# Readout of a selective scan: half of the token blocks accumulated by ScalarE and GpSimd instead of VectorE

**Profiler page.** The page is one execution under the profiler, slowest core; times in us unless marked ns, Lnnn a source line. Parts: engine busy times, 40 slices in busy tenths (PEclk is TensorE's granted clock), DMA queues, the critical chain, the costliest instruction groups (busy, mean ns, idle before and its releaser), DMA issues.

```text
span 4779.7 us, 86718 instructions
## 1 busy us (share of the span) xinstructions
PE 4062.4 (85%) x24732; PEld 3124.3 (65%) x24732; DVE 4570.1 (96%) x6439; ACT 2605.7 (55%) x4022; POOL 2753.1 (58%) x3986
## 2 busy tenths in 40 slices
PE   4888888888888888888888888888888888888888
PEld 2566666666666666666666666666666666666666
DVE  2999999999999999999999999999999999999999
ACT  3655555555555555555555555555555555555553
POOL 3556656556556566565665565665655655656643
PEclk7999999999999999999999999999999999999999
DMA  1000000000000000000000000000000000000000
GB/s 46 5 10 6 8 8 10 10 6 10 6 10 10 11 6 7 9 10 10 6 10 6 11 10 10 6 8 8 10 10 6 10 6 10 10 11 6 8 3 10
DMA packets 44207, 44.58 MB, mean 9 GB/s; under 512 B 6969, under 2 KB 43330, under 8 KB 43634
## 3 DMA queue, kind: packets, MB, share of 16 engines
q1 hardware_dynamic: 43634, 37.97, 2.5%
HBM read 21.18 MB, written 16.78 MB: 8 GB/s over the span
## 4 chain that ended last, share of the span: by engine, by line
PE 51%; DVE 26%; issue 18%; DVEq 2%; ACT 2%; POOL 1%; SPq 0%; DMA 0%; ACTq 0%; POOLq 0%
PE ps_s L1016 20%; PE ps_x L1120 12%; PE ps_h L1130 11%; DVE h L943 10%; DVE yT L959 8%; PE ps_f L1016 6%; DVE acc L930 4%; ACT dA L749 1%; DVE wide L909 1%; PE ps_f L1074 1%; DVE yT L955 1%; DVE dt L897 1%; PE ps_s L1093 1%; DVEq L943 0%; DVEq L941 0%
## 5 line engine op out<-in xcount | busy, mean ns | idle before, releaser
L943 DVE TENSOR_TENSOR_SCAN h<-dA,state,ps_x 128x512 f32<-128x512 f32 x2048 | 2598.6, 1269 | 111.5 <-PE ps_x L1120 71.7
L591 POOL TENSOR_SCALAR xb<-duT,bc 128x512 f32<-128x512 f32 x2048 | 1407.7, 693 | 1190.1 <-PE ps_x L1120 1179.6
L749 ACT ACTIVATE dA<-dt,A 128x512 f32<-128x512 f32 x2048 | 1421.5, 714 | 438.7 <-DVE h L943 435.4
L1130 PE MATMUL ps_h<-ident,h 128*128 128x128 f32 x8192 | 1277.3, 279 | 291.2 <-DVE h L943 286.2
L959 DVE SCALAR_TENSOR_TENSOR yT<-ps_h,bc,yT 128x512 f32<-128x512 f32 x1920 | 1387.5, 723 | 0.2
L1120 PE MATMUL ps_x<-ident,xb 128*128 128x128 f32 x8192 | 1266.1, 278 | 94.0 <-DVE h L943 84.3
L1120 PEld LDWEIGHTS ps_x<-ident,xb 128*128 128x128 f32 x8192 | 1012.1, 143 | 413.8 <-DVE h L943 166.0
L1130 PEld LDWEIGHTS ps_h<-ident,h 128*128 128x128 f32 x8192 | 952.1, 143 | 405.7 <-DVE h L943 371.7
L1016 PE MATMUL ps_s<-w_exp,xnT 128*128 128x512 f32 x3072 | 978.0, 426 | 177.9 <-DVE acc L930 134.8
L1016 PEld LDWEIGHTS ps_s<-w_exp,xnT 128*128 128x128 f32 x3072 | 499.5, 189 | 454.8 <-DVE acc L930 186.2
L573 POOL TENSOR_TENSOR u<-u,dt 128x512 f32<-128x512 f32 x384 | 490.0, 1276 | 2.0 <-POOL u L567 0.2
(11 more groups left out here) (118 smaller groups left out, 3530.9 us busy)
## 6 DMA issues: line engine op xcount, KB each, us to landing
xin<-in_L_attn_x_dram SPq DMA_DIRECT2D x32, 512.0 KB, 3.8
out_dram<-acc SPq DMA_DIRECT2D x128, 128.0 KB, 1.7
xb<-in_L_attn_in_proj_w_dram SPq DMA_DIRECT2D x1, 1024.0 KB
yT<-in_L_ffn_We_dram SPq DMA_DIRECT2D x1, 1024.0 KB
u<-in_L_ffn_We_dram SPq DMA_DIRECT2D x1, 1024.0 KB
xb<-in_L_attn_fc_w_dram SPq DMA_DIRECT2D x2, 256.0 KB
xb<-n_L_attn_out_proj_w_dram SPq DMA_DIRECT2D x1, 512.0 KB
dA<-in_L_attn_x_proj_w_dram SPq DMA_DIRECT2D x1, 96.0 KB
```

The lines of the kernel that those rows point to most:

```text
L591: pool.tensor_scalar(xb[:, n % 2, t, :], duT[:, ck.part, t, :], bc[:, ck.part, t, R + n:R + n + 1], 1.0, ALU.mult, ALU.mult).then_inc(xb_r ...
L749: act.activation(dA[:, k, :], dt[:, ck.part, k, :], ACT.Exp, scale=A[:, k, n:n + 1]).then_inc(dA_ready, 1)
L943: dve.tensor_tensor_scan(h[:, n % 2, k, :], dA[:, k, :], ps_x[q % 2][:], state[:, slot_before(ck), n, k:k + 1], ALU.mult, ALU.add).then_in ...
L1130: last = pe.transpose(ps_h[t % 2][:, k * P:(k + 1) * P], h[:, n % 2, k, t * P:(t + 1) * P], ident[:])
```

**Starting point.**

| | before |
|---|---|
| median of three runs | 4780.11 us (4779.3 to 4792.73) |
| profiled execution, span | 4779.7 us |
| VectorE busy | 4570.1 us (96%) |
| TensorE busy | 4062.4 us (85%), weight loads 3124.3 us (65%) |
| GpSimd busy | 2753.1 us (58%) |
| ScalarE busy | 2605.7 us (55%) |
| largest wait | GpSimd's scaling by B for TensorE's `turn_x`: 1179.6 us, 383 times |

**Computes.**

```python
u  = silu(conv(xc));  dt = softplus(dt_low @ dt_proj_w.T + dt_proj_b);  A = -exp(A_log)
def step(h, t):
    h   = exp(dt_t[..., None] * A) * h + (dt_t * u_t)[..., None] * B_t[:, None, :]
    y_t = einsum('bdn,bn->bd', h, C_t)          # the readout: y += C[:, n] * h[:, :, n]
    return h, y_t
out = ((y + u * D) * silu(z)) @ out_proj_w.T @ fc2_w.T + fc2_b
return x + out + moe(xn)
```

**Modification.** VectorE keeps the readout of token blocks 0 and 1. For blocks 2 and 3 ScalarE evicts `ps_h`, scaled by C, into a new buffer `hs` (straight into `yT` for state 0), one step after the transposition is written, and GpSimd adds `hs` to `yT` one step later. The semaphore `y_added` becomes three: `y_added_dve`, `h_scaled` and `y_added_pool`; `turn_h` waits for the one that stands for the bank's reader. The transposed dt * u, `duT`, has one buffer instead of one for each of two chunks.

```diff
+Y_DVE = (0, 1)
+Y_POOL = (2, 3)
+Q_Y_SCALE = 1
+Q_Y_ADD = 2
...
-        duT = sb("duT", [P, 2, TB, DI])
+        duT = sb("duT", [P, TB, DI])
+        hs = sb("hs", [P, 2, len(Y_POOL), DI])
...
+            def add_scaled(ck, n, t):
+                j = Y_POOL.index(t)
+                pool.wait_ge(h_scaled, h_scaled_count(ck, n, t))
+                if n > 1:
+                    pool.wait_ge(*y_added_at(ck, n - 1, t))
+                apart(pool, passed)
+                pool.tensor_tensor(yT[:, t, :], yT[:, t, :], hs[:, n % 2, j, :], ALU.add).then_inc(y_added_pool, 1)
...
                         add_expert(ck, q)
+                    add_scaled_behind(ck, q, has_steps, has_back or (has_steps and not (ck.is_int() and ck.index == 0)))
...
-                        if k == 0:
-                            wait(act, xb_ready, f.count(NSTATE * TB, -NSTATE * TB))
-                        act.copy(duT[:, f.part, k, :], bank[:]).then_inc(duT_ready, 1)
+                        wait(act, xb_ready, f.count(NSTATE * TB, k + 1 - TB))
+                        act.copy(duT[:, k, :], bank[:]).then_inc(duT_ready, 1)
...
+            def scale_h(ck, n, t):
+                i = DT * n + t
+                j = Y_POOL.index(t)
+                act.wait_ge(h_filled, ck.count(STEPS, i + 1))
+                scale = bc[:, ck.part, t, R + NSTATE + n:R + NSTATE + n + 1]
+                if n == 0:
+                    if j == 0:
+                        act.wait_ge(bc_ready, ck.count(1, 1))
+                    wait(act, side_filled, side_count(ck, (YG, t)))
+                    act.activation(yT[:, t, :], ps_h[t % 2][:], ACT.Identity, scale=scale).then_inc(h_scaled, 1)
+                else:
+                    if n > 2:
+                        act.wait_ge(*y_added_at(ck, n - 2, t))
+                    act.activation(hs[:, n % 2, j, :], ps_h[t % 2][:], ACT.Identity, scale=scale).then_inc(h_scaled, 1)
...
                     if has_steps:
                         decay(ck, q)
+                    scale_h_behind(ck, q, has_steps, has_back or (has_steps and not (ck.is_int() and ck.index == 0)))
                     if has_front:
                         front(f, q)
...
                         scan(ck, q)
-                    if q >= DT:
+                    if q % DT not in Y_DVE:
+                        pass
+                    elif q >= DT:
                         if has_steps:
                             add_y(ck, q // DT - 1, q % DT)
...
-                wait(pe, y_added, ck.count(STEPS, i - 1))
+                if t >= 2:
+                    pe.wait_ge(*h_taken_at(ck, n, t - 2))
+                elif n > 0:
+                    pe.wait_ge(*h_taken_at(ck, n - 1, t + 2))
```

More of the change, by code:

```diff
@@ L268, in mamba_moe_kernel @@
         h_filled = sem("h_filled")
-        y_added = sem("y_added")
+        y_added_dve = sem("y_added_dve")
+        y_added_pool = sem("y_added_pool")
+        h_scaled = sem("h_scaled")
         gT_ready = sem("gT_ready")
@@ L362, in mamba_moe_kernel, with h_scaled_count, y_added_at, h_taken_at @@
         N_GATE = len(Q_TOP2) + len(Q_SHARE)
+        NY_DVE, NY_POOL = len(Y_DVE), len(Y_POOL)
+        def h_scaled_count(ck, n, t):
+            return ck.count(NSTATE * NY_POOL, NY_POOL * n + Y_POOL.index(t) + 1)
+        def y_added_at(ck, n, t):
+            if t in Y_DVE:
+                return y_added_dve, ck.count(NSTATE * NY_DVE, NY_DVE * n + Y_DVE.index(t) + 1)
+            return y_added_pool, ck.count((NSTATE - 1) * NY_POOL, NY_POOL * (n - 1) + Y_POOL.index(t) + 1)
+        def h_taken_at(ck, n, t):
+            if t in Y_DVE:
+                return y_added_at(ck, n, t)
+            return h_scaled, h_scaled_count(ck, n, t)
         def side_count(ck, job):
@@ L590, in scale_b @@
                     apart(pool, passed)
-                pool.tensor_scalar(xb[:, n % 2, t, :], duT[:, ck.part, t, :], bc[:, ck.part, t, R + n:R + n + 1],
+                pool.tensor_scalar(xb[:, n % 2, t, :], duT[:, t, :], bc[:, ck.part, t, R + n:R + n + 1],
                                    1.0, ALU.mult, ALU.mult).then_inc(xb_ready, 1)
@@ L605, in add_expert, with add_scaled_behind @@
                                            scaled[:, j, :], ALU.add).then_inc(moe_added_pool, 1)
+            def add_scaled(ck, n, t):
[5 more added lines that the diff above has]
+                pool.tensor_tensor(yT[:, t, :], yT[:, t, :], hs[:, n % 2, j, :], ALU.add).then_inc(y_added_pool, 1)
+            def add_scaled_behind(ck, q, has_steps, has_before):
+                at = q - Q_Y_ADD
+                n, t = at // DT, at % DT
+                if t in Y_POOL:
+                    if n > 1:
+                        if has_steps:
+                            add_scaled(ck, n - 1, t)
+                    elif n < 1 and has_before:
+                        add_scaled(ck.step(-1), NSTATE - 1 + n, t)
             def save_state(ck, n):
@@ L716, in front @@
                     bank = take(f, (BC, 0))
-                    wait(act, y_added, f.count(STEPS, -STEPS))
+                    wait(act, y_added_dve, f.count(NSTATE * NY_DVE, -NSTATE * NY_DVE))
                     act.copy(bc[:, f.part, :, :], bank[:, 0:TB * XD].rearrange("p (t x) -> p t x", t=TB)).then_inc(bc_ready, 1)
@@ L749, in decay, with scale_h_behind @@
                 act.activation(dA[:, k, :], dt[:, ck.part, k, :], ACT.Exp, scale=A[:, k, n:n + 1]).then_inc(dA_ready, 1)
+            def scale_h(ck, n, t):
[12 more added lines that the diff above has]
+                    act.activation(hs[:, n % 2, j, :], ps_h[t % 2][:], ACT.Identity, scale=scale).then_inc(h_scaled, 1)
+            def scale_h_behind(ck, q, has_steps, has_before):
+                at = q - Q_Y_SCALE
+                n, t = at // DT, at % DT
+                if t in Y_POOL:
+                    if n > 0:
+                        if has_steps:
+                            scale_h(ck, n - 1, t)
+                    elif has_before:
+                        scale_h(ck.step(-1), NSTATE - 1 + n, t)
             def scale_expert(ck, q):
@@ L955, in add_y @@
                     dve.tensor_scalar(yT[:, t, :], ps_h[t % 2][:], bc[:, ck.part, t, R + NSTATE:R + NSTATE + 1],
-                                      None, ALU.mult).then_inc(y_added, 1)
+                                      None, ALU.mult).then_inc(y_added_dve, 1)
                 else:
-                    dve.wait_ge(y_added, ck.count(STEPS, i - TB + 1))
+                    dve.wait_ge(*y_added_at(ck, n - 1, t))
                     dve.scalar_tensor_tensor(yT[:, t, :], ps_h[t % 2][:],
                                              bc[:, ck.part, t, R + NSTATE + n:R + NSTATE + n + 1],
-                                             yT[:, t, :], ALU.mult, ALU.add).then_inc(y_added, 1)
+                                             yT[:, t, :], ALU.mult, ALU.add).then_inc(y_added_dve, 1)
             def steps(ck, has_back=True, has_front=True, has_norm=True, has_steps=True):
@@ L1090, in fill_side @@
                 elif kind == YG:
-                    pe.wait_ge(y_added, b.count(STEPS, STEPS - TB + k + 1))
+                    pe.wait_ge(*y_added_at(b, NSTATE - 1, k))
                     for i in range(DT):
@@ L1127, in turn_h @@
                     pe.wait_ge(scan_done, ck.count(STEPS, DT * (n + 1)))
-                wait(pe, y_added, ck.count(STEPS, i - 1))
+                if t >= 2:
+                    pe.wait_ge(*h_taken_at(ck, n, t - 2))
+                elif n > 0:
+                    pe.wait_ge(*h_taken_at(ck, n - 1, t + 2))
+                elif not (ck.is_int() and ck.index == 0):
+                    pe.wait_ge(*h_taken_at(ck.step(-1), NSTATE - 1, t + 2))
                 for k in range(DT):
```

**Predicted.** VectorE was taken to bound the kernel where the change acts; 4.8 us saved per chunk, 154 us over 32 chunks, gave about 4,626 us. With about a third of the gain given back: 4,680 us, range 4,570 to 4,830.

**Effect.** The edit cost 4.5% of the run time.

| | before | after |
|---|---|---|
| median of four runs | 4786.42 us | 5003.05 us (4997.26 to 5005.68) |
| ratio, 95% interval | | 1.0447 [1.0428, 1.0466] |
| profiled execution, span | 4779.7 us | 5003.8 us |
| VectorE busy | 4570.1 us (96%) | 4276.8 us (85%) |
| GpSimd busy | 2753.1 us (58%) | 3980.5 us (80%) |

A forecast was written before the change was run, and what follows sets the result against it.

The forecast's parts named there:

- a stretch lasts as long as its busiest engine is busy: In each of five parts of a chunk, the time is the largest of TensorE's, VectorE's and GpSimd's busy times after the change.
- the convolution: Second part of the chunk, four states: GpSimd 30.8 + 10.2 = 41.0 us, longer than the 36.8 of before.
- the sum: The five parts of a chunk added up: 142.4 us instead of 147.2, 4.8 us per chunk, 154 us over 32 chunks.
- The third stretch: Third part of the chunk, two states: VectorE sets the time, 15.5 us instead of 18.4.
- a third of the gain: About this much given back because a PSUM bank comes free by ScalarE, which stands behind its own waits.
- The first three states: First part of the chunk: VectorE sets the time, 23.3 us instead of 27.6.
- the way to the other side: GpSimd's overload, +4.2 us per chunk, paid in full, other parts at old lengths: about 4,915 us; chance of slower 0.21.

**Why the prediction was wrong.**

- **Main cause.** GpSimd's additions cost 474 us, and the rest of the change, VectorE's relief with ScalarE's eviction, brings 260 us. With the change complete but GpSimd's additions left out, the kernel took 4529.05 us, against 4788.65 us for the kernel before in the same session and 5003.05 us with them. Two idle additions per state on GpSimd, put into the kernel before, gave 5015.34 us, as much as the whole change.

- **The step that failed: a stretch lasts as long as its busiest engine is busy.** A chunk goes through 16 states of the scan, and the prediction took, in each of five stretches of states, the longest of three engines' busy times as the time. That made a chunk 4.8 us shorter, of which it gave back a third; measured, a chunk is 7.7 us longer. The rule failed on both sides. In the convolution, states 4 to 7, it had GpSimd at 41.0 us in place of a stretch of 36.8 us, a loss of 4.2 us. Measured, these states went from 35.5 to 43.1 us, a loss of 7.6 us, and without the additions they take 31.8 us, so the additions cost 11.3 us there. On the side of the gain, the same rule without GpSimd's additions makes a chunk about 131 us (23.3, 32.7, 15.5, 36.2 and 23.3) instead of 147.2, a gain of some 520 us in all; measured, the kernel without them gained 260 us.

- **Load, and a stall that no busy time shows.** In one chunk GpSimd was busy 37.5 of the 42.7 us of the convolution's four states. That alone is about 6 us more than the 31.4 us of the same stretch without additions, and this part is load. In the other 5.2 us GpSimd stood idle, which no engine's busy time accounts for. 3.8 of them lie in the state behind the stall that the next point tells of: GpSimd was busy 6.29 of its 10.10 us, and TensorE, at a granted clock of 0.79, all of it. In the mean that state took 10.0 us, and 7.2 us without the additions, where the clock was 1.00.

- **What the sum left out: small operations of VectorE shut out by GpSimd.** While GpSimd's instructions follow each other without a gap, a small VectorE operation between SBUF tensors can be kept out over many of them. A copy of 128x3 elements, 0.16 us in the median before, took 6.5 us over seven GpSimd instructions in nearly every chunk, and ended 0.02 to 0.03 us after GpSimd's first gap began. The scans behind it waited, then TensorE, and then GpSimd. With pauses put into GpSimd's stream behind each small operation, the kernel took 4917.73 us instead of 5003.05, with all work where it was. So 85 us of the loss came back with the gaps. How the rest of the 474 us divides between load, shutting out and TensorE's clock stays open, because the pauses cost GpSimd 224 us in its two largest new waits alone. It stays open too why some operations got in between two GpSimd instructions without a gap, as a multiplication of 128x32 elements did after 2.2 us in nearly every chunk of the changed kernel.

- **It is not the copy.** With that copy on ScalarE the kernel took 5029.57 us, no less: a 128x32 multiplication was then shut out for 10.0 us. The first theory after the result, that the copy itself was the cause, fell with that.

- **The third stretch and ScalarE.** The prediction had states 8 and 9 fall by 2.9 us (18.4 to 15.5) by VectorE's relief. They rose by 3.2 us, from 17.3 to 20.5. This is the largest single miss of the sum, 6.1 us per chunk, against 3.4 us in the convolution. GpSimd's additions are 1.5 us of it: without them the two states took 19.0 us. About 2 us are ScalarE's: held in order behind each eviction, it comes too late with the decay factors around the two places in a chunk where it computes Silu. The scans waited 172.1 us for them, against 3.1 us in the kernel before. Written two steps earlier, the factors brought the two states from 19.0 to 17.1 us, but saved only 50 us in the kernel without additions (4479.46 against 4529.05) and 23 us in the changed kernel, as later states grew. The prediction foresaw that a bank would come free only by ScalarE, behind its own waits, and gave a third of the gain for it. Why VectorE's relief brings nothing below 17.1 us in these states was not taken apart.

- **What was right.** The readout costs VectorE 724 ns and GpSimd's addition 1304 ns (723 and 1276 were taken). The first three states fell by 3.8 us, from 26.3 to 22.5 (4.3 us foreseen). The range's upper end, 4,830 us, and the way to the other side, 4,915 us, were both too low. That way had the overload of GpSimd in the convolution paid in full and the other stretches unchanged. With the measured 7.6 us in place of 4.2 it gives about 5,023 us, close to the 5003.05 measured. That is partly luck: the other stretches did not stay as they were, but a gain of 3.8 us in the first and losses in the later ones nearly cancel.

- **How the stretches were read.** The stretches of the chunk began 6.6 us ahead of its first scan. Cut at the scans, the convolution's four states took 34.4 us, not 36.8, and GpSimd was busy 27.6 us in them, not 30.8. With 10.2 us of additions that makes 37.8 us, just what was measured (37.5), but an overload of 3.4 us, less than the 4.2 of the prediction. So GpSimd's busy time was priced well, and the cut is not why the loss came out too small.

- **Open.** ScalarE's eviction with the addition left on VectorE took 5116.05 us, more than the whole change. VectorE is not relieved there and adds from SBUF at 762 ns; it lost most in states 8 and 9 (22.5 us against 17.3), but why the time is that long was not taken apart. No run kept both buffers of the transposed dt*u with the change; the kernel without GpSimd's additions has the single buffer too and took 4529.05 us, so the buffer is not what made the change slower.

**What to carry to other kernels.**

Work moved to an idle engine is priced at the stretch where that engine is fullest, cut at the borders of the work itself, and not by its mean share of the span; GpSimd, at 58% in the mean, was busy 27.6 of 34.4 us in the convolution's states. The busy time is then only a lower bound of the stretch. Before GpSimd is filled up, look for VectorE's small operations between SBUF tensors that fall into the same stretch: they may have to wait for a gap, and what stands in order behind them waits too. If such an operation shows a length far over its shortest, moving it may only hand the wait to the next; look at GpSimd's gaps first.

**What the runs showed of the hardware that was not expected.**

- With the history copies on ScalarE, a VectorE multiplication of 128x32 elements that takes 160 ns at its shortest took 10.0 us while eleven GpSimd instructions started without a gap; reductions on the same tile stayed at 170 to 177 ns. In the changed kernel another multiplication of that size took 2.2 us and ended between two GpSimd instructions without a gap.
- TensorE's clock is lower around the long stalls: where it had stood 5.49 us without work, its mean granted clock was 0.81 in that state and 0.79 in the next, in which it was busy all 10.10 us. The mean of the run fell from 0.981 to 0.937.
- Waits put into GpSimd's stream made the changed kernel 85 us faster, 5003.05 to 4917.73 us.
- In the kernel before, the two small copies on ScalarE instead of VectorE gave 4732.5 us against 4788.81 us, 56 us for 76 us of VectorE's busy time.
